# Attention's value products with the exponentials as stationary operand, so that queries land on output rows

**Profiler page.** The page is one execution under the profiler, slowest core; times in us unless marked ns, Lnnn a source line. Parts: engine busy times, 40 slices in busy tenths (PEclk is TensorE's granted clock), DMA queues, the critical chain, the costliest instruction groups (busy, mean ns, idle before and its releaser), DMA issues.

```text
span 686.4 us, 21645 instructions
## 1 busy us (share of the span) xinstructions
PE 547.9 (80%) x6636; PEld 458.3 (67%) x6636; DVE 446.3 (65%) x1764; ACT 367.9 (54%) x1171; POOL 336.4 (49%) x468
## 2 busy tenths in 40 slices
PE   0699998999989989986926769878888887887880
PEld 0367776777767766664715659768788777887770
DVE  3588999899999999984762325345544445444444
ACT  0466776666666666662424537555545545555430
POOL 1332217766666667774054280444544544446445
PEclk9999999999999999998565879999999999899785
DMA  9322223222222222222021222344444434343333
GB/s 324 109 42 40 42 38 70 63 67 63 63 66 49 50 49 52 55 47 66 14 65 43 67 78 82 95 112 126 133 113 116 125 111 121 111 119 108 108 89 96
DMA packets 123535, 58.13 MB, mean 85 GB/s; under 512 B 53793, under 2 KB 118689, under 8 KB 123169
## 3 DMA queue, kind: packets, MB, share of 16 engines
q1 hardware_dynamic: 112640, 34.90, 20.7%
q0 software_dynamic: 8192, 16.79, 8.5%
q10 hardware_dynamic: 2592, 5.07, 1.9%
HBM read 28.14 MB, written 24.64 MB: 77 GB/s over the span
## 4 chain that ended last, share of the span: by engine, by line
PE 36%; issue 8%; another core or an unknown queue 3%; DVE 2%; SPq 2%; POOL 2%; ACT 2%; DMA 1%; ACTq 0%; POOLq 0%; DVEq 0%
PE chb L664 18%; PE pp L687 6%; PE pv L687 5%; PE tp L679 2%; POOL ga L1277 2%; PE pv L539 1%; ACT sil L469 1%; SPq L334 1%; PE chb L578 1%; DVE yb L1171 1%; SPq L305 0%; PE chb L587 0%; ACT wcur L486 0%; PE pm L615 0%
## 5 line engine op out<-in xcount | busy, mean ns | idle before, releaser
L1277 POOL DMA_INDIRECT ga<-expert_out,row_all x128 | 122.3, 955 | 142.8 <-DVE yb L1171 89.1
L1208 POOL DMA_INDIRECT expert_in<-xn,slot_r x128 | 126.8, 991 | 124.6 <-DVE slot_r L840 99.7
L664 PE MATMUL chb<-xbT,wcur 128*128 128x128 f32 x1152 | 166.6, 292 | 0.0
L664 PEld LDWEIGHTS chb<-xbT,wcur 128*128 128x128 f32 x1152 | 154.1, 208 | 0.0
L1164 DVE TENSOR_TENSOR hT<-sil,chb 128x256 f32<-128x256 f32 x144 | 60.5, 420 | 119.6 <-ACT sil L469 85.2
L382 ACT ACTIVATE pT<-chb 128x512 f32<-128x512 f32 x128 | 76.6, 599 | 94.8 <-PE chb L587 57.9
L469 ACT ACTIVATE sil<-chb 128x256 f32<-128x256 f32 x144 | 55.4, 385 | 134.1 <-PE chb L664 76.7
L486 ACT COPY wcur<-wgu 128x512 f32 x144 | 90.5, 629 | 5.8 <-issue 5.5
L857 DVE TENSOR_REDUCE mx<-chb 128x8 f32<-128x512 f32 x128 | 85.8, 679 | 4.0 <-PE chb L587 2.5
L679 PE MATMUL tp<-ident,xb 128*128 128x128 f32 x144 | 43.2, 300 | 42.5 <-issue 39.2
L606 PE MATMUL pp<-wp,xyT 128*128 128x272 f32 x128 | 49.7, 472 | 13.4 <-ACT xyT L395 8.6
(11 more groups left out here) (140 smaller groups left out, 1109.1 us busy)
## 6 DMA issues: line engine op xcount, KB each, us to landing
xb<-expert_in SPq DMA_DIRECT2D x144, 64.0 KB
expert_out<-yb SPq DMA_DIRECT2D x72, 128.0 KB
xa<-x SPq DMA_DIRECT2D x16, 256.0 KB
out<-oo SPq DMA_DIRECT2D x32, 128.0 KB
qk<-qk SPq DMA_DIRECT2D x64, 48.0 KB
wgu<-w_gu ACTq DMA_DIRECT2D x1, 2048.0 KB, 9.0
expert_in<-xn,slot_r POOLq DMA_INDIRECT x128
ga<-expert_out,row_all POOLq DMA_INDIRECT x128
```

What stands on the lines that cost most here:

```text
L664: last = nc.tensor.matmul(chb[:, b % 4, n * P:(n + 1) * P], wcur[:, b % 3, n * P:(n + 1) * P], xbT[:, b % 4, :], start=True, stop=True)
L1208: nc.gpsimd.indirect_dma_start(xs_dram, bass.IndirectOffsetOnAxis(ap=slot_r[:, q % 4, 2 * v + k:2 * v + k + 1], axis=0), xn2[:, t % 16, :] ...
L1277: nc.gpsimd.indirect_dma_start(ga[:, q % 2 * TPS + v, j, :], None, ys_dram[0:blocks * P, :], bass.IndirectOffsetOnAxis(ap=row_all[:, q * T ...
```

**Old kernel.**

| | before |
|---|---|
| time, median of 3 runs | 690.77 us (687.03 to 692.26) |
| profiled execution | 688.35 us, span 686.4 us |
| PE busy (matmul) | 547.9 us, 80% |
| PEld busy (weight load) | 458.3 us, 67% |
| DVE (VectorE) busy | 446.3 us, 65% |
| ACT (ScalarE) busy | 367.9 us, 54% |
| POOL (GpSimd) busy | 336.4 us, 49% |

**Computes.**

```python
scores = jnp.einsum('bhqd,bhkd->bhqk', q, k_full) * scale      # 16 heads, 8 wide
scores = jnp.where(mask[None, None], scores, finfo.min)        # window of 32 keys
att = jax.nn.softmax(scores, axis=-1)
y = jnp.einsum('bhqk,bhkd->bhqd', att, v_full)
...
x = x + out_projection(mix_pairs(y))
x = x + mixture_of_experts(layernorm(x))
```

**Modification.** The operands of the value products change places: for each of the four query heads of a group (`j`), chunk and half, 32 columns of `pT` are stationary, and the values are the moving operand. `vext` gets four columns more per chunk (`VX` = 36), which hold ones for the keys of their head, so that the sums come out in columns 32 to 35 of each 36. Queries lie on the output's rows, `nd` and its transposition go, and reciprocal and product read PSUM. The product is issued before the rotary product (`t12`) and no longer after it.

```diff
+VX = KF + KV
-        vtok, vext = sb("vtok", [P, 8, KF]), sb("vext", [P, 8, CH, KF])
+        vtok, vext = sb("vtok", [P, 8, KF]), sb("vext", [P, 8, CH, VX])
...
             def weigh_values(t):
                 pe.wait_ge(exp_ok, 2 * t + 2)
                 pe.wait_ge(v_in, (t // TPS + 1) * KV * 16)
-                wait(pe, nd_ok, t)
-                for what in range(2):
+                wait(pe, y_ok, t)
+                for j in range(J):
                     for half in range(2):
                         for c in range(CH):
                             first = t % TPS == 0 and c == 0
                             if half == 1 and first:
                                 continue
-                            if what == 1:
-                                lhs = oneblk[:, :]
-                            elif half == 0:
-                                lhs = vext[:, t % 8, c, :]
+                            if half == 0:
+                                values = vext[:, t % 8, c, :]
                             else:
-                                lhs = vext[:, t % 8, c - 1, :] if c else vext[:, t % 8 - 1, CH - 1, :]
-                            last = nc.tensor.matmul(pv[c * WIN:(c + 1) * WIN, what * P:(what + 1) * P], lhs,
-                                                    pT[:, t % 4, c, half * P:(half + 1) * P],
+                                values = vext[:, t % 8, c - 1, :] if c else vext[:, t % 8 - 1, CH - 1, :]
+                            at = half * P + j * WIN
+                            last = nc.tensor.matmul(pv[c * WIN:(c + 1) * WIN, j * VX:(j + 1) * VX],
+                                                    pT[:, t % 4, c, at:at + WIN], values,
                                                     start=(half == 0), stop=(half == 1 or first),
                                                     tile_position=(0, c * WIN))
                 last.then_inc(pv_done, 1)
...
                     dve.wait_ge(pv_done, t + 1)
                     wait(dve, y_ok, t)
-                    nc.vector.transpose(nd[:, :], pv[:, 0:2 * P]).then_inc(nd_ok, 1)
+                    weighed = pv[:, 0:J * VX].rearrange("p (j z) -> p j z", z=VX)
+                    nc.vector.reciprocal(rec[:, :].rearrange("p (j g) -> p j g", j=J), weighed[:, :, KF:VX])\
+                      .then_inc(rec_ok, 1)
...
-                    dve.wait_ge(nd_ok, t + 1)
-                    nc.vector.reciprocal(rec[:, :], nd[:, P:2 * P].rearrange("p (h d) -> p h d", d=HD)[:, :, 0])\
-                      .then_inc(rec_ok, 1)
+                    dve.wait_ge(rec_ok, t + 1)
+                    wait(dve, batch_done, batches(t - 2 + L_TY))
+                    nc.vector.tensor_tensor(y[:, t % 2, :].rearrange("p (j g d) -> p j g d", j=J, d=HD),
+                                            weighed[:, :, 0:KF].rearrange("p j (g d) -> p j g d", d=HD),
+                                            rec[:, :].rearrange("p (j g) -> p j g", j=J).unsqueeze(3)
+                                            .to_broadcast([P, J, KV, HD]), ALU.mult).then_inc(y_ok, 1)
...
-            nc.gpsimd.memset(vext[:, :, :, :], 0.0).then_inc(c_mem, 1)
+            nc.gpsimd.memset(vext[:, :, :, :], 0.0).then_inc(ones_ok, 1)
+            pool.wait_ge(ones_ok, 1)
+            for g in range(KV):
+                nc.gpsimd.memset(vext[g * WIN:(g + 1) * WIN, :, :, KF + g], 1.0).then_inc(c_mem, 1)
```

More of the change, by code:

```diff
@@ L56 @@
 C_FIRST = 5
-MEM = 8
+MEM = 11
 S_MOE = NT + L_PV
@@ L125, in kernel_body @@
 def kernel_body(nc, x, w_proj, rope, gain, wo_self, wo_pair, mix_self, mix_pair, w_router,
-                w_gu, w_dn, ident_in, oneblk_in, eyes_in, masks_in, selg_in, tri_in, region_in, cells_in, out):
+                w_gu, w_dn, ident_in, eyes_in, masks_in, selg_in, tri_in, region_in, cells_in, out):
     xs_dram = nc.dram_tensor("expert_in", (BASE * P, DIM), F32, kind="Internal").ap()
@@ L150, in kernel_body @@
         ident = sb("ident", [P, P])
-        oneblk = sb("oneblk", [P, KF])
         eyes, masks = sb("eyes", [P, P], BF16), sb("masks", [P, 3, 4 * P], BF16)
@@ L172, in kernel_body @@
         pT = sb("pT", [P, 4, CH, 2 * P])
-        nd, rec = sb("nd", [P, 2 * P]), sb("rec", [P, HEADS])
+        rec = sb("rec", [P, HEADS])
         y = sb("y", [P, 2, QF])
@@ L229, in kernel_body @@
         scores_done, max_ok, tm_done, stm_ok = sem("scores_done"), sem("max_ok"), sem("tm_done"), sem("stm_ok")
-        exp_ok, pv_done, nd_ok, y_ok = sem("exp_ok"), sem("pv_done"), sem("nd_ok"), sem("y_ok")
+        exp_ok, pv_done, y_ok, ones_ok = sem("exp_ok"), sem("pv_done"), sem("y_ok"), sem("ones_ok")
         wo_done, x2_ok, xn2_ok, lg_done = sem("wo_done"), sem("x2_ok"), sem("xn2_ok"), sem("lg_done")
@@ L248, in kernel_body @@
                      (wop, wo_pair), (mixs, mix_self), (mixp, mix_pair), (wr, w_router),
-                     (oneblk, oneblk_in), (eyes, eyes_in), (masks, masks_in), (selg, selg_in), (tri, tri_in),
+                     (eyes, eyes_in), (masks, masks_in), (selg, selg_in), (tri, tri_in),
                      (region, region_in), (cells, cells_in))
@@ L647, in _ @@
                 step(s)
-            pe.wait_ge(nd_ok, NT)
+            pe.wait_ge(y_ok, NT)
             pe.wait_ge(c_moe, 32)
@@ L943, in step @@
                       .then_inc(t12_ok, 1)
[L945 to L952, removed]
                 if a is not None:
@@ L1337, in _constants @@
         "ident_in": np.eye(P, dtype=f),
-        "oneblk_in": np.repeat(np.repeat(np.eye(KV), WIN, 0), HD, 1).astype(f),
         "eyes_in": np.tile(np.eye(WIN), (CH, 4)).astype(bfloat16),
```

**After the run.** The kernel now needs 1.0% more time.

The changed kernel takes 698.18 us (median of 16 runs) and the kernel before 690.41 us in the same comparison: a ratio of 1.0104, 95% interval 1.0074 to 1.0133. It is slower by 1%; 681 us had been forecast.

A forecast was written before the change was run, and what follows sets the result against it. TensorE, near 4.25 us a step, was taken to bound attention; with 0.2 us of waits the step is about 4.45 us, 0.15 to 0.2 us less on 64 tiles, some 10 us: 681 us, between 664 and 708.

The forecast's parts named there:

- a short pass takes 15 to 17 ns, so the value products last 1.0 us and TensorE stays near 4.25 us a step: TensorE's value products in attention: 62 passes of 36 columns at 16 ns take 1.0 us, against 0.96 us for 31 passes.
- The forecast step of 4.45 us: Attention's step per tile: TensorE near 4.25 us bounds it, with 0.2 us of waits left; 4.64 us before.
- VectorE ends last in most steps, and dropping its 442 ns transposition frees it: Attention: VectorE, busy 55.96 of 60 us, falls from about 4.3 to about 3.9 us a step without the transposition.
- stays near its time: VectorE's product that gives y in attention: reading PSUM now, it should stay near its 329 ns.
- It ends slower if each short pass keeps to the 27 ns of a serial weight load: Value products: 62 x 27 ns = 1.7 us lifts TensorE to 4.9 us a step, kernel about 710 us; slower by over 1%: 0.28.

**Why the prediction was wrong.**

- **The main cause.** The change made the value products up to 64 short passes a tile (about 9 ns apart), and GpSimd's indirect scatters, the writes that carry normalized tokens to their experts' rows, stop such a run: with a scatter over them the products of a tile took 2.10 us, without one 0.63 us. The pauses sum to 53.7 us in the profiled execution. With the scatters replaced by plain writes of the same bytes the changed kernel took 655.13 us and the kernel before, treated alike, 677.25 us: the change gains 22 us without the scatters and loses 8 us with them (698.18 against 690.41 us).
- **The step that failed: TensorE's term, "a short pass takes 15 to 17 ns, so the value products last 1.0 us and TensorE stays near 4.25 us a step".** It took the rate of an undisturbed burst for the rate of all steps, and put at nothing what GpSimd's scatters do to such a burst. Of tiles 15 to 50, 26 of 36 had a scatter over their value products, and those took 2.10 us (1.69 us over all 36). The forecast step of 4.45 us came out as 5.04 us in that stretch. The undisturbed pass was mis-sized the other way: 64 ran in 0.57 us, 9 ns each. The figure of 15 to 17 ns was not worked out from rows; 31 ns scaled from 128 to 36 columns is 8.7 ns.
- **"VectorE ends last in most steps, and dropping its 442 ns transposition frees it" was right.** In the first 14 tiles, before any scatter, a step went from 4.19 to 3.84 us. With plain writes for scatters, VectorE was busy 59.16 of 60 us before and 58.77 after, and the step went from 4.68 to 4.19 us: 0.49 us, the transposition and a little more. There VectorE still bounded the step after the change, and not TensorE as forecast. The product that reads PSUM took 251 ns (329 ns from SBUF), so "stays near its time" erred on the safe side.
- **"It ends slower if each short pass keeps to the 27 ns of a serial weight load" named the right side and the wrong reason.** No row gives the 27 ns. Passes in the early steps ran at 9 ns with the same loads. The sum of that road, 62 x 27 ns = 1.7 us, met the average of 1.69 us only by chance.
- **Why the kernel before hardly felt the scatters.** Its value products were 31 passes of 128 columns on average: 0.81 us without a scatter over them and 0.88 us with one. With plain writes for scatters its step fell by 0.12 us, that of the changed kernel by 0.85 us. One reason that fits: the hold stops new work for a fixed time, and long passes already issued run on through it. With the values padded to 112 columns the pauses shrank from 1.47 to 0.67 us in a tile with a scatter over its products, while the passes streamed three times as much. The Trainium skill, "TensorE: Matmul & The Clock Gate", section "Architectural detail: the array is 16× 32×32, not 1× 128×128", gives TensorE's queue a depth of 64. By that, 64 queued instructions are 32 passes with their loads, and I estimate them to cover about 0.29 us at the 36-column pace and 0.74 us at the 112-column pace; the measured pauses fit that, since at 112 columns most such tiles kept one pause of the two. The other reason is where in the step a scatter falls: in the kernel before with both scatters put behind the value products, nine tiles in which a scatter started 0.33 to 0.56 us ahead of the products took 1.73 us, long passes and all. How much each reason gives was not separated.
- **What was ruled out.** Bytes: the same 64 KB written from SyncE's queue or plainly from GpSimd left the value products at 0.53 to 0.57 us, and the same bytes as indirect writes in the same early steps gave 1.3 to 2.2 us. Count of passes, loads and instructions: unchanged in the run with plain writes, which was the fast one.
- **What stays open.** Which link the indirect write holds was not shown; that it is the issue of instructions is read from the run with values padded to 112 columns and from the profile's "issue" label, not seen directly. The plain write is also shorter on GpSimd (0.56 against 1.0 us), so its run does not price the hold alone. Putting both scatters of a step behind its value products in the changed kernel did not test it: it gave 696.33 us, because GpSimd fell a step behind at every fourth tile and put both scatters into the next products. Of the 9.3 us between the profiled spans, 3.8 us lie between the first and last tile's value products; 1.3 us ahead of them and 4.2 us behind were not explained. With plain writes the two kernels differ by 0.2 us behind them.

**What to carry to other kernels.**

A rate read from a burst of short instructions holds only for what else the chip does in that burst: check the same stretch with each other engine's DMA issues over it, above all indirect ones from GpSimd. Before splitting a few long passes into many short ones, ask how much time the issued work covers when issue stops. When a profile shows both candidates for the bottleneck less busy than before and the idle time as "issue", line up the pauses with the timeline of every other engine, also of those that hand the waiting engine nothing.

**What the hardware showed that was not expected.**

- One indirect write issued on GpSimd (about 1.0 us in the trace) paused TensorE's short passes twice: they came back some 0.6 us after its start (205.27 to 205.90), did two to four, and came back for good some 1.4 us after it (206.65), which is after the write's own record had ended. Passes of 128 columns were paused as well where a scatter had started 0.33 to 0.56 us ahead of them (1.73 us in place of 0.81).
- A plain write of the same size from GpSimd (0.56 us) did nothing of the kind: two pauses in the whole trace, against 77.
- Matmuls of 36 columns into the four column groups started about 9 ns apart, each with a weight load of 109 ns (64 in 0.57 us).
